# Batch-norm moments on VectorE for the first LayerNorm of every chunk

## What was changed

For chunks 1 to 7, `residual1` becomes a plain add without a running sum; a new `moments1` behind it runs `bn_stats` on each of the 4 tiles and `bn_aggr` on each, on VectorE. GpSimd's `stats1` takes mean and variance from there, and ScalarE's `squares1` is gone.

```diff
@@ -327,8 +327,15 @@
                 pool.tensor_tensor(shift[:, tiles], nmean[:, tiles], rstd[:, tiles], ALU.mult).then_inc(shift_ready, 1)
 
             def stats1(n):
-                mean(n, res1, sum1, nmean1, nmean1_ready)
-                deviation(n, ssq1_done, ssq1, rstd1, rstd1_step, nmean1, shift1, shift1_ready)
+                pool.wait_ge(ssq1_done, n * NT + NT)
+                pool.nop(nofuse=True)
+                pool.tensor_scalar(nmean1[:], meanvar[:, :, 0], -1.0, None, ALU.mult).then_inc(nmean1_ready, 1)
+                pool.tensor_scalar(rstd1[:], meanvar[:, :, 1], EPS, None, ALU.add).then_inc(rstd1_step, 1)
+                pool.wait_ge(rstd1_step, n * 2 + 1)
+                pool.tensor_tensor(rstd1[:], rstd1[:], mhalf[:], ALU.pow).then_inc(rstd1_step, 1)
+                pool.wait_ge(nmean1_ready, n)
+                pool.wait_ge(rstd1_step, n * 2 + 2)
+                pool.tensor_tensor(shift1[:], nmean1[:], rstd1[:], ALU.mult).then_inc(shift1_ready, 1)
 
             def mean2(c, *part):
                 mean(c, res2, sum2, nmean2, nmean2_ready, *part)
@@ -501,9 +508,6 @@
                 for t in tiles:
                     act.activation(dst[:, t], r[:, t], ACT.Identity, bias=shift[:, t:t + 1],
                                    scale=rstd[:, t:t + 1]).then_inc(ready, 1)
-
-            def squares1(n, tiles=range(NT)):
-                squares(n - 1, xin[n % 2], nmean1, nmean1_ready, ssq1, ssq1_done, tiles)
 
             def norm1(n, stored_before=True):
                 if stored_before:
@@ -544,7 +548,6 @@
                     xT_high(n + 1)
                 silu(c, 1, 3)
                 magnitude(c, 1, 2)
-                squares1(n)
                 magnitude(c, 1, 3)
                 if turn_more:
                     qk_high(n + 1, 0)
@@ -581,7 +584,6 @@
                 silu(0, 1, 2)
                 magnitude(0, 1, 0)
                 magnitude(0, 1, 1)
-                squares1(1)
                 silu(0, 1, 3)
                 magnitude(0, 1, 2)
                 xT_high(2)
@@ -750,7 +752,19 @@
 
             def residual1(n, banks=ps_a):
                 dve.wait_ge(x_loaded[n % 2], n // 2 * 16 + 16)
-                residual(n, wo_done, banks, xin[n % 2], sum1, res1)
+                dve.wait_ge(shift1_ready, n - 1)
+                for t in range(NT):
+                    dve.wait_ge(wo_done, n * PAIRS + t // 2 + 1)
+                    dve.tensor_tensor(xin[n % 2][:, t], banks[t // 2][:, (t % 2) * V:(t % 2 + 1) * V],
+                                      xin[n % 2][:, t], ALU.add).then_inc(res1, 1)
+
+            def moments1(n):
+                for t in range(NT):
+                    dve.wait_ge(res1, n * NT + t + 1)
+                    dve.bn_stats(moments[:, t], xin[n % 2][:, t]).then_inc(moment_step, 1)
+                for t in range(NT):
+                    dve.wait_ge(moment_step, NT + 1 + (n - 1) * NT + t + 1)
+                    dve.bn_aggr(meanvar[:, t], moments[:, t]).then_inc(ssq1_done, 1)
 
             def residual2(c, banks=ps_y):
                 residual(c, y_done, banks, x1[c % 2], sum2, res2)
@@ -838,6 +852,7 @@
                 times_up(c, 1, 1)
                 hs_low(c, 0, 0)
                 residual1(n)
+                moments1(n)
                 times_up(c, 1, 2)
                 hs_low(c, 0, 1)
                 times_up(c, 1, 3)
@@ -960,6 +975,7 @@
                 select(0, 0, 1)
                 low_down(0)
                 residual1(1)
+                moments1(1)
                 times_up(0, 1, 2)
                 hs_low(0, 0, 0)
                 hs_low(0, 0, 1)
```

## What the kernel has to compute

```python
def _layernorm(x, axis=-1, eps=1e-05):
    m = jnp.mean(x, axis=axis, keepdims=True)
    v = jnp.var(x, axis=axis, keepdims=True)
    return (x - m) / jnp.sqrt(v + eps)

x = _layernorm(x + attention(x))        # the first one: this change
x = _layernorm(x + sparse_ffn(x))       # silu(x Wg) * (x Wu), the 2 largest of every 4 kept, times Wd
```

## The kernel as it stood

| | before |
|---|---|
| time, median of 3 runs | 429.85 us (428.21 to 430.14) |
| profiled execution, its own time | 426.37 us |
| span of that execution | 424.5 us |
| TensorE busy (matmul) | 404.5 us, 95% |
| VectorE busy | 324.5 us, 76% |
| ScalarE busy | 195.0 us, 46% |
| GpSimd busy | 142.8 us, 34% |
| TensorE's share of the chain that ended last | 84% |
| VectorE's share of that chain | 8% |
| mean granted TensorE clock | 0.988 |

### One profiled run, no edit

The page is one execution under the profiler, slowest core; times in us unless marked ns, Lnnn a source line. Parts: engine busy times, 40 slices in busy tenths (PEclk is TensorE's granted clock), DMA queues, the critical chain, the costliest instruction groups (busy, mean ns, idle before and its releaser), DMA issues.

```text
span 424.5 us, 6634 instructions
## 1 busy us (share of the span) xinstructions
PE 404.5 (95%) x2515; PEld 358.3 (84%) x2519; DVE 324.5 (76%) x561; ACT 195.0 (46%) x399; POOL 142.8 (34%) x197
## 2 busy tenths in 40 slices
PE   6996896999999999999999999999999999989994
PEld 3886785989988898889988898898989898878893
DVE  2576459895897869896897868796797968777994
ACT  4532354642283515734184514835085513735551
POOL 2308300604272224503272234603272143715023
PEclk9999999799999999999999999999999999999998
DMA  3957000290015300170014300160004100100002
GB/s 95 313 143 232 0 0 2 64 257 1 2 51 126 98 2 0 58 216 2 2 42 115 117 2 0 52 173 2 2 7 129 38 2 1 51 0 0 2 2 99
DMA packets 19974, 26.53 MB, mean 62 GB/s; under 512 B 2147, under 2 KB 15462, under 8 KB 19942
## 3 DMA queue, kind: packets, MB, share of 16 engines
q1 hardware_dynamic: 19654, 25.64, 20.9%
q10 hardware_dynamic: 288, 0.46, 0.3%
HBM read 12.72 MB, written 4.20 MB: 40 GB/s over the span
## 4 chain that ended last, share of the span: by engine, by line
PE 84%; DVE 8%; POOL 3%; ACT 2%; issue 1%; DMA 1%; POOLq 0%; DVEq 0%; SPq 0%
PE ps_g L1049 7%; PE ps_g L1051 7%; PE ps_g L1050 7%; PE ps_y L1182 6%; PE ps_u L1049 6%; PE ps_u L1051 6%; PE ps_u L1050 6%; PE ps_y L1184 6%; PE ps_y L1183 6%; PE ps_a L1099 4%; PE ps_a L1051 3%; PE ps_a L1049 3%; PE ps_a L1050 3%; PE ps_a L1117 2%; PE ps_a L1116 2%; PE ps_a L1055 2%
## 5 line engine op out<-in xcount | busy, mean ns | idle before, releaser
L471 ACT ACTIVATE sil_all<-ps_g 128x512 f32<-128x512 f32 x64 | 37.8, 591 | 101.8 <-PE ps_g L1051 101.5
L1182 PE MATMUL ps_y<-wd_h,hs_h 128*128 128x256 f32 x224 | 66.3, 296 | 3.6 <-DVE hs_l L666 3.6
L767 DVE TENSOR_TENSOR h_all<-sil_all,ps_u 128x512 f32<-128x512 f32 x64 | 43.7, 684 | 28.5 <-PE ps_u L1051 24.5
L1183 PE MATMUL ps_y<-wd_l,hs_h 128*128 128x256 f32 x224 | 64.0, 286 | 0.0
L1184 PE MATMUL ps_y<-wd_h,hs_l 128*128 128x256 f32 x224 | 63.9, 285 | 0.0
L477 ACT ACTIVATE habs<-h_all 128x512 f32<-128x512 f32 x64 | 39.9, 626 | 31.4 <-DVE h_all L767 29.1
L1049 PE MATMUL ps_g<-x1T_h,wgu_h 128*128 128x512 f32 x128 | 52.1, 407 | 0.0
L1049 PE MATMUL ps_u<-x1T_h,wgu_h 128*128 128x512 f32 x128 | 50.8, 397 | 0.0
L1051 PE MATMUL ps_g<-x1T_h,wgu_l 128*128 128x512 f32 x128 | 50.6, 395 | 0.0
L1051 PE MATMUL ps_u<-x1T_h,wgu_l 128*128 128x512 f32 x128 | 50.5, 395 | 0.0
L1050 PE MATMUL ps_u<-x1T_l,wgu_h 128*128 128x512 f32 x128 | 50.5, 394 | 0.0
(11 more groups left out here) (213 smaller groups left out, 997.4 us busy)
## 6 DMA issues: line engine op xcount, KB each, us to landing
xT_in<-in_x_t SPq DMA_DIRECT2D x16, 256.0 KB, 4.0
xin<-in_x SPq DMA_DIRECT2D x8, 512.0 KB, 3.8
qdup<-qk SPq DMA_DIRECT2D x14, 256.0 KB, 3.9
kst<-k SPq DMA_DIRECT2D x28, 128.0 KB, 2.8
out_y<-x SPq DMA_DIRECT2D x7, 512.0 KB, 2.9
h_all<-in_w_gu SPq DMA_DIRECT2D x4, 512.0 KB, 8.2
kst<-qk SPq DMA_DIRECT2D x14, 128.0 KB, 3.8
x<-in_w_down SPq DMA_DIRECT2D x1, 512.0 KB, 4.6
```

The source lines that it names most:

```text
L471: act.activation(sil[m % 2], ps_g[m % 2][:], ACT.Silu).then_inc(sil_ready, 1)
L767: dve.tensor_tensor(h[g][:, m], sil[m % 2], ps_u[m % 2][:], ALU.mult).then_inc(h_ready, 1)
L1182: pe.matmul(dst, hs_h[g][:, m, cols], wd_h[:, g, j], start=opens, stop=False, skip_group_check=True)
L1183: pe.matmul(dst, hs_h[g][:, m, cols], wd_l[:, g, j], start=False, stop=False, skip_group_check=True)
```

## Forecast, written ahead of the run

The prediction took TensorE to bound the kernel, busy for 95% of the span. Its terms, 5.0 - 1.6 = 3.4 us slower on 429.85 us, gave 433.2 us, with a range of 430.2 to 435.4.

## On the chip

New time over old: 1.0105, so slower.

| | before | after |
|---|---|---|
| time, median of 6 runs each on one chip | 428.0 us (427.1 to 430.14) | 433.12 us (431.45 to 433.35) |
| ratio to before | | 1.0105, 95% interval 1.0072 to 1.0137 |
| profiled execution, its own time | 426.37 us | 433.2 us |
| span of that execution | 424.5 us | 431.4 us |
| mean granted TensorE clock in it | 0.988 | 0.982 |

The change makes the kernel about 1% slower: by 5.1 us between the medians, and by 4.5 us between the means of the six runs (428.37 against 432.85), which the ratio goes by; its interval is 3.1 to 5.9 us. ScalarE lost 12.8 us of work, VectorE gained 9.9, and GpSimd, which has the same number of instructions to run, gained 10.4.

The account below looks back on a forecast made before the run.

Parts of the forecast that it names:

- That TensorE's waits decide, and that work taken off ScalarE brings nothing by itself: Whole kernel: only TensorE's waits count; about 2 us of squares leave ScalarE, which TensorE does not wait for in most turns.
- Five waits in turns 1 to 5, of 1.0 us each, 5.0 us: Query and key product, turns 1 to 5: low half of x about 1.5 us later, TensorE stalls 1.0 us each, 5.0 slower.
- Turn 0 has more slack and should not stall: Turn 0, query and key product: more slack than in turns 1 to 5, so no stall and no time added.
- Turn 6 gains 1.6 us, as the normalised chunk comes sooner: Turn 6, TensorE's 1.82 us wait for the normalised chunk: chunk comes 1 to 2 us sooner, 1.6 us gained once.
- The sum, 3.4 us slower, 433.2 us: Whole kernel: 5.0 us of stalls less 1.6 us gained, 3.4 us slower, added to a base of 429.85 us.

## Review

### Why the prediction came near while its terms were off

The kernel became 1% slower because the eight moment instructions per chunk hold VectorE for 1.6 us in front of the low halves that TensorE waits for. TensorE then waits in turns 1 to 5 for the low half of the next chunk's x, and longer than before in turn 0 for the low half of the first hidden chunk. With the moments read over 32 columns in place of 256 in turns 1 to 6, and nothing else changed, the waits in turns 1 to 5 were gone and the kernel took 428.61 us, 1.0001 times the kernel before (0.9974 to 1.0028); with the moments merely added to the kernel before, and used by nobody, it took 434.93 us, 1.0141 times (1.0101 to 1.018).

- **That TensorE's waits decide, and that work taken off ScalarE brings nothing by itself.** Right. ScalarE's busy time fell by 12.8 us, and no wait of TensorE in turns 1 to 5 was shortened by it, since there was none to shorten.
- **Five waits in turns 1 to 5, of 1.0 us each, 5.0 us.** The place, the count and the mechanism were right, the size was too large: 0.72 to 0.74 us each, 3.6 in all. The moments took 1.59 us of VectorE in place of the 1.65 forecast. But the low half was ready only 1.28 us later, counted from the start of the residual (5.23 to 6.51 us), where 1.5 was forecast, as the wait of 0.15 us went and the instructions behind it followed without a gap. Against that, TensorE had 0.69 us to spare (175.42 to 176.11), where the prediction took 0.5, with the weights loaded 0.2 us ahead of the product; in the trace the load starts 0.12 us ahead (175.99), and where the product has to wait, it starts together with the first matmul, which puts the second one 0.10 us later. The low half is 1.28 - 0.69 = 0.59 us too late, 0.05 us pass from its end to the matmul, and with the 0.10 us this makes 0.74, of which 0.48 are shown as idle.
- **Turn 0 has more slack and should not stall.** This step failed. It looked only at the query and key product, which indeed did not wait there. But in turn 0 both low halves of the hidden chunk stand behind the moments, and TensorE already waited 3.62 us for the first of them before the change. Where TensorE waits already, the slack is zero, and what is added in front lengthens the wait: it became 5.16 us, 1.54 more. With the moments cut to 32 columns in turn 0 alone it was 4.20 us. The view of waits before had that row at its top. How much of the 1.54 us lasts to the end is not settled. That last kernel took 432.15 us, 1.0088 times the kernel before (1.006 to 1.0116), which fits a full microsecond won back and none; and in its trace, which has the low clock in nearly the same place as the kernel before, a wait longer by 0.58 us left TensorE only 0.08 us behind at the transposes of the turn, as more of the low clock fell into idle time.
- **Turn 6 gains 1.6 us, as the normalised chunk comes sooner.** This step failed too. The chunk was ready 8.0 us after the residual in the changed kernel (371.51 to 379.52) and 7.9 before (364.76 to 372.66; the 7.2 of the prediction was read in turn 2), and TensorE's wait stayed, 1.82 against 1.89 us. The gain itself came: from the residual to the variance plus epsilon it took 4.18 us with the squares (364.76 to 368.94) and 2.15 with the moments (371.51 to 373.66). It was lost behind them: variance plus epsilon took 1.32 us where it had taken 0.20, and the shift 1.23 where it had taken 0.28, 2.1 us more. The prediction took GpSimd's steps to cost what they had cost. But with the moments in front of them, two VectorE instructions of 1.2 us that take both operands from SBUF came to lie on these two steps, which ended 0.1 us after them (373.66 to 374.98 under 373.67 to 374.89; 376.25 to 377.48 under 376.19 to 377.42). Before, that had happened to the negated mean, for 1.18 us. Reading the variance without a stride changed neither. With the two opening instructions swapped, variance plus epsilon took 0.23 us and the negated mean 1.31: the delay belongs to what VectorE does at that moment, and not to the operation.
- **The sum, 3.4 us slower, 433.2 us.** Measured 433.12, and that this is so near is luck. The sum was 5.0 - 1.6 + 0; the traces show 3.6 + 0.1 + at most 1.5, or 3.7 to 5.2 us, beside 5.1 between the medians and 4.5 between the means. The base was 429.85 us in the three runs known then and 428.0 in all six, 1.85 too high, and this made up for a change that was forecast too small, by 1.1 us against the means and 1.7 against the medians.

"VectorE: DVE Perf Modes" of the Trainium skill gives, in the section on the TRN2 errata, (N + 151) / 0.96 ns for an fp32 add of N elements per partition. For the moments that would be an estimate of 424 ns at 256 columns and 191 ns at 32, and the traces show 412 and 177 ns (medians), 12 and 14 less. The 224 columns between them cost 235 ns, 1.05 per column, and 177 ns at 32 columns is mostly a part that does not shrink with the columns. Two widths are too few to show that the duration is a straight line.

The clock in the start-up adds to the difference of the two traces, not to the account above. The trace of the changed kernel has the lower clock at about 37 to 47 us (granted clock 0.56 from 36 to 46) and, shorter, up to 81.5; that of the kernel before has it only up to about 80 (0.66 from 70 to 80). No changed instruction has run by 47 us. With short moments in turn 0 the pattern was that of the kernel before (1.00 and 0.66); the other four kernels of the experiments had a low stretch at 36 to 46 us as the changed one has. Whether the change makes that one more frequent is open.

### What to carry to other kernels

Before instructions are put on an engine that is not the bottleneck, list everything behind them in that engine's order that the bottleneck waits for, in every stage and not only in the steady one, and take each slack from the trace: it is the time between the end of the producer and the start of the consumer, and it is zero wherever the bottleneck already waits. Then half a microsecond too much in a turn is paid once per turn, however idle the engine is on average. And where a gain rests on small GpSimd instructions, lay VectorE's long instructions with two operands in SBUF beside their new times: each that falls on one of them can add its whole length, here 1.2 us, and work that is put on VectorE moves all of these.

### What the runs showed of the hardware

- GpSimd instructions on 4 elements per partition took 0.20 to 0.28 us alone and up to 1.77 us beside VectorE. All 128 that took over 0.45 us in the seven traces ended 0.06 to 0.10 us after a VectorE instruction with both operands in SBUF; one beside a VectorE multiply with an operand in PSUM took 0.23 us. With two independent instructions swapped, the long duration went to the one that now met VectorE's: variance plus epsilon fell from 1.32 to 0.23 us and the negated mean rose from 0.23 to 1.31, in six of seven turns; in the other turn the first of the two met it, and took 1.3 us in either order. With the moments merely added to the kernel before, and GpSimd's work left as it was, the negated mean of turn 6 no longer met VectorE's instruction and fell from 1.18 to 0.23 us. The rest is read from the times side by side.
- A VectorE moment instruction took 412 ns for 256 columns and 177 ns for 32, and four of them behind each other start 0.33 us apart at 256. An aggregate takes about 150 ns, and four take 0.28 us until the next instruction starts.
